# Moving the direction masks and the threshold's verdict of a top-k search from VectorE to GpSimd

**Profiler page.** The page is one execution under the profiler, slowest core; times in us unless marked ns, Lnnn a source line. Parts: engine busy times, 40 slices in busy tenths (PEclk is TensorE's granted clock), DMA queues, the critical chain, the costliest instruction groups (busy, mean ns, idle before and its releaser), DMA issues. The chain is left out here.

```text
span 4165.5 us, 54025 instructions
## 1 busy us (share of the span) xinstructions
PE 3328.5 (80%) x15624; PEld 1554.3 (37%) x15864; DVE 3184.1 (76%) x6410; ACT 2684.5 (64%) x4577; POOL 1282.4 (31%) x3980
## 2 busy tenths in 40 slices
PE   6999947887688777886876688888777888887997
PEld 3444423333233333332333233333333333333444
DVE  4666759888888798887887888888688898883333
ACT  1222228888588688886886788888688888882111
POOL 1222224322133543222344332333443223341000
PEclk9999968999899889998997899999879999998998
DMA  3111220000010110000001000010110000002221
GB/s 115 65 64 64 79 58 17 11 9 9 7 21 15 25 27 12 9 8 15 16 20 35 12 10 10 10 21 12 24 30 13 10 7 10 13 16 95 76 76 46
DMA packets 221736, 123.85 MB, mean 30 GB/s; under 512 B 188164, under 2 KB 206852, under 8 KB 221316
## 3 DMA queue, kind: packets, MB, share of 16 engines
q1 hardware_dynamic: 221316, 119.36, 10.2%
HBM read 76.28 MB, written 42.99 MB: 29 GB/s over the span
## 5 line engine op out<-in xcount | busy, mean ns | idle before, releaser
L903 PE MATMUL banks<-pT,v_sb 128*65 128x512 f32 x2176 | 1177.8, 625 | 26.5 <-ACT oT L1007 25.1
L992 ACT ACTIVATE pT<-banks 128x512 f32<-128x512 f32 x1088 | 635.6, 592 | 503.1 <-PE banks L875 495.8
L850 PE MATMUL banks<-k_sb,q_sb 128*128 128x512 bf16 (+3 forms) x1188 | 470.1, 396 | 336.6 <-DVE sc L1136 298.8
L1136 DVE TENSOR_SCALAR_CACHE_REDUCE sc<-banks 128x1024 f32<-128x1024 f32 (+7 forms) x768 | 673.9, 903 | 41.5 <-PE banks L855 30.0
L1163 DVE MAX8 near<-keys 128x8 f32<-128x256 f32 (+14 forms) x480 | 653.5, 1361 | 16.5
L983 ACT ACTIVATE junk<-sc,t_all 128x256 fp8e4<-128x256 f32 (+14 forms) x480 | 599.4, 1249 | 34.2 <-DVE sc L1136 32.4
L983 ACT ACTIVATE junk<-sc,tt 128x256 fp8e4<-128x256 f32 (+14 forms) x480 | 597.0, 1246 | 4.1 <-POOL tt L1047 4.1
L983 ACT ACTIVATE junk<-sc,tiny 128x256 fp8e4<-128x256 f32 (+14 forms) x480 | 595.3, 1246 | 0.9 <-DVE sc L1148 0.8
L852 PE MATMUL banks<-k_sb,q_sb 96*128 96x512 bf16 (+3 forms) x1280 | 497.1, 399 | 89.6 <-DVE sc L1136 84.4
L869 PE MATMUL banks<-q_sb,k_sb 128*128 128x512 bf16 x940 | 380.8, 405 | 175.3 <-DVE mk L1277 85.4
L875 PEld LDWEIGHTS banks<-eye,mk 128*128 128x128 bf16 x4352 | 356.2, 102 | 294.9 <-issue 61.6
(11 more groups left out here) (230 smaller groups left out, 4342.7 us busy)
## 6 DMA issues: line engine op xcount, KB each, us to landing
q_sb<-scratch_qk SPq DMA_DIRECT2D x896, 32.0 KB, 1.9
scratch_qk<-parts SPq DMA_DIRECT2D x16, 960.0 KB, 3.7
a_x<-in_x SPq DMA_DIRECT2D x16, 512.0 KB, 4.3
scratch_x<-a_x SPq DMA_DIRECT2D x16, 512.0 KB, 3.0
scratch_attn<-o_sb SPq DMA_DIRECT2D x128, 64.0 KB, 1.6
c_xn<-scratch_attn SPq DMA_DIRECT2D x16, 512.0 KB, 3.6
c_x<-scratch_x SPq DMA_DIRECT2D x16, 512.0 KB, 4.5
out<-c_x SPq DMA_DIRECT2D x16, 512.0 KB, 2.6
```

Source lines behind the costliest of these rows:

```text
L850: nc.tensor.matmul(r_slot(n)[:, j:j + wj], q_sb[:, p % QS, 0, h, :], k_sb[:, group[p] % 2, 0, col:col + wj], start=True, stop=False)
L903: nc.tensor.matmul(psum[0:VP, 6, :], v_sb[:, group[p] % 2, kb, :], pT[:, n % PTS, :], start=(kb == 0), stop=(kb == blocks[p] - 1)).then_in ...
L992: nc.scalar.activation(pT[:, tn % PTS, :], psum[:, 4 + n % 2, :], ACT.Exp, scale=SCALE)\
L1136: v.tensor_scalar(sc[:, p % SCS, h, c * CHUNK:c * CHUNK + w], r_slot(n)[:, 0:w], 0.0, None, ALU.add, ALU.max, accum_out=mx[:, p % 4, c, h: ...
```

**Timings so far.**

| | us |
|---|---|
| time, median of 3 runs | 4169.12 (4164.02 to 4169.69) |
| time of the profiled execution itself | 4167.25 |
| its span | 4165.5 |
| busy in the span: TensorE, VectorE, ScalarE, GpSimd | 3328.5, 3184.1, 2684.5, 1282.4 |
| busy in the attention stage, 640 to 3560 us, in the same order | 2293.64, 2469.72, 2318.56, 1023.44 |
| TensorE's weight loads (scores) waiting for VectorE's evacuations | 480.5 in 242 waits |
| its matmuls (scores) waiting for the same | 298.8 in 104 waits |
| GpSimd's second update waiting for ScalarE's signs | 766.4 in 100 waits |

**Reference program.**

```python
draft = einsum(qr, kr) + causal                       # 32 heads, 2048 x 2048
_, draft_indices = top_k(draft, num_remain)           # num_remain = max(128, 2048 - int(2048*0.9)) = 205
mask = full(neg); mask[draft_indices] = 0.0
attn = softmax(einsum(qr, kr) / sqrt(32) + mask + causal)
out = einsum(attn, v) @ Wo.T
```

**Modification.** The side of each head and query was found by VectorE (`directions`): a comparison gives 0 or 1, which is shifted and or-ed to one of two bit patterns. Now GpSimd subtracts a bound that is lower by a half, multiplies by 4 and clamps the result between two floating-point numbers whose bits are the same two patterns. The verdict, two operations of VectorE, becomes three of GpSimd (`judge`), placed after `fold` in its order. The constant table gets one more column.

```diff
+FLIP_LOW, FLIP_BOTH = 2.0 ** -63 - 2.0 ** -87, 2.0 - 2.0 ** -23
...
+        tab[r, TAB_HALF] = 2 * k - width - 0.5
...
 def selectors(p):                                       # GpSimd
     pool.wait_ge(sm["sign"], sign_no[p, 2, REP - 1] + 1)
...
+    link(gp.tensor_scalar(side[:, :], sgn[:, p % 3, 2, :], b.tab[:, tile_of[p], TAB_HALF:TAB_HALF + 1], 4.0,
+                          ALU.subtract, ALU.mult))
+    gp.tensor_scalar(turns[:, p % 2, :], side[:, :], FLIP_LOW, FLIP_BOTH, ALU.max, ALU.min)\
+        .then_inc(sm["turn"], 1)
     link(gp.tensor_scalar(d, sgn[:, p % 3, 2, :], b.tab[:, tile_of[p], TAB_TURN:TAB_TURN + 1], None,
                           ALU.subtract))
...
+def judge(p):                                           # GpSimd
+    pool.wait_ge(sm["dk"], chosen[p + 1])
+    if p >= 2 and chosen[p - 1]:
+        pool.wait_ge(sm["flagged"], chosen[p - 1])
+    signs, product = (low[:, j, :] for j in range(2))
+    link(gp.tensor_scalar(signs, dk[:, p % 2, 1, :], 1.0, None, ALU.min))
+    link(gp.tensor_tensor(product, signs, dk[:, p % 2, 0, :], ALU.mult))
+    gp.tensor_scalar(bad[:, p % 2, :], product, 0.0, None, ALU.is_le).then_inc(sm["bad"], 1)
...
         if here(j + 1):
             fold(j + 1)
+        if searching(j):
+            judge(j)
         if searching(j + 2):
             first_update(j + 2)
...
-def directions(p):                                      # VectorE
-    dve.wait_ge(sm["sign"], sign_no[p, 2, REP - 1] + 1)
-    link(v.tensor_scalar(dirn[:, :], sgn[:, p % 3, 2, :], b.tab[:, tile_of[p], TAB_TURN:TAB_TURN + 1],
-                         None, ALU.is_ge))
-    link(v.tensor_scalar(flip[:, :], dirn[:, :], 29, 0x1FFFFFFF, ALU.logical_shift_left,
-                         ALU.bitwise_or))
-
 def nearest(p, h):
+    if h == 0:
+        dve.wait_ge(sm["turn"], chosen[p + 1])
+    flip = turns[:, p % 2, :].bitcast(I32)
...
 def choose(p):
...
     v.tensor_reduce(dk[:, p % 2, :, :], pick[:, :, :, :], AX.X, ALU.add).then_inc(sm["dk"], 1)
-    dve.wait_ge(sm["dk"], chosen[p + 1])
-    link(v.scalar_tensor_tensor(verdict[:, :], dk[:, p % 2, 1, :], 1.0, dk[:, p % 2, 0, :], ALU.min, ALU.mult))
-    v.tensor_scalar(bad[:, p % 2, :], verdict[:, :], 0.0, None, ALU.is_le).then_inc(sm["bad"], 1)
...
-                    if searching(j):
-                        directions(j)
```

More of the change, by code:

```diff
@@ L45 @@
 WINDOW = 7
-(TAB_Z, TAB_SLOPE, TAB_K, TAB_COUNT, TAB_OPEN, TAB_INVN, TAB_TURN, TABS) = range(8)
+(TAB_Z, TAB_SLOPE, TAB_K, TAB_COUNT, TAB_OPEN, TAB_INVN, TAB_TURN, TAB_HALF, TABS) = range(9)
 GAP = 2.0 ** -19
+FLIP_LOW, FLIP_BOTH = 2.0 ** -63 - 2.0 ** -87, 2.0 - 2.0 ** -23
 U = 3
@@ L741, in phase_b @@
         sel = sb("sel", [P, 2, 2, REP, 8])
-        dirn = sb("dirn", [P, REP], I32)
-        flip = sb("flip", [P, REP], I32)
+        side = sb("side", [P, REP])
+        turns = sb("turns", [P, 2, REP])
+        low = sb("low", [P, 2, REP])
         near = sb("near", [P, REP, 8])
@@ L746, in phase_b @@
         dk = sb("dk", [P, 2, 2, REP])
-        verdict = sb("verdict", [P, REP])
         bad = sb("bad", [P, 2, REP], BF16)
@@ L762, in phase_b @@
         psum = b.psum
-        sm = semaphores(nc, ctx, "fill rs evac sign t1 t2 df sel key dk top bad flagged flg mask go st ex pv ot otr norm mf "
+        sm = semaphores(nc, ctx, "fill rs evac sign t1 t2 df turn sel key dk top bad flagged flg mask go st ex pv ot otr norm mf "
                         "vchain pchain", "b")
@@ L1167, in choose @@
                     bits = near[:, :, :].bitcast(I32)
-                    link(v.tensor_tensor(bits, bits, wide(flip[:, :]), ALU.bitwise_xor))
+                    link(v.tensor_tensor(bits, bits, wide(turns[:, p % 2, :].bitcast(I32)), ALU.bitwise_xor))
                     link(v.tensor_scalar(bits, bits, 2, None, ALU.logical_shift_left))
@@ L1205, in fall_back @@
                         dist = one_js[:, 1:2]
-                        u, m, low, mid = (eq[:, j, :] for j in range(4))
+                        u, m, under, mid = (eq[:, j, :] for j in range(4))
                         then(v.tensor_copy(one_js[:, :], js[:, p % 2, :, head].rearrange("p j o -> p (j o)")))
-                        then(v.tensor_copy(turn, flip[:, head]))
+                        then(v.tensor_copy(turn, turns[:, p % 2, head].bitcast(I32)))
                         then(v.tensor_scalar(z0.bitcast(I32), s.bitcast(I32), 2, turn, ALU.logical_shift_right,
@@ L1221, in fall_back @@
                         then(v.tensor_scalar(u, u, GAP, None, ALU.subtract))
-                        then(v.tensor_tensor(low, m, u, ALU.mult))
-                        then(v.tensor_tensor(low, low, n16[:, :], ALU.mult))
+                        then(v.tensor_tensor(under, m, u, ALU.mult))
+                        then(v.tensor_tensor(under, under, n16[:, :], ALU.mult))
                         then(v.tensor_tensor(mid, m, n16[:, :], ALU.mult))
```

**Effect.** Change in run time: +0.61%.

| | us | ratio to before |
|---|---|---|
| time after, median of 4 runs | 4192.28 (4186.51 to 4197.38) | 1.0061, 95% interval 1.0043 to 1.0078 |
| time before, on the same occasion | 4166.69 (4164.02 to 4169.69) | |
| the profiled execution after: time, span | 4186.51, 4184.4 | |

The change makes the kernel slower by 0.6%, some 25 us, although VectorE does less. First the busy times of the page after: engine, busy us, share of the span, instructions.

What follows compares the result with a forecast made beforehand. No engine was taken as full; the attention loop per pair, through last sign and first key, was the bound. +26 us, -17 at best and some +5 to 10 summed to about +14: 4181 us, range 4145 to 4212.

Steps and rivals of the forecast that it cites:

- The loop runs through the first key: Attention stage: whatever lies between ScalarE's last sign and VectorE's first key is on the loop in most pairs.
- The price of the handover: Last sign to first key: two GpSimd operations plus about 0.05 us handover start the key some 0.27 us later.
- 97 pairs at full price, +26 us: The later first key costs +26 us over the 97 of 120 searched pairs where VectorE waited for the sign.
- The saving of up to 17 us in pairs where VectorE is late: In the other 23 pairs VectorE saves both stretches, 0.76 us: -17 us at best.
- the verdict's 0.27 us: Two verdict operations leave VectorE before the differences, 0.27 us; in 97 pairs mostly lost in its sign wait.
- The second update delayed by the operations ahead of it, +5 to 10 us: GpSimd's two more operations delay the second update about 0.7 us where already last, as in 27 waits of the differences.
- The verdict before the end of normalisation in wide tiles, later in narrow ones: GpSimd's verdict should come before normalisation ends in wide tiles, later in narrow ones; no separate size given.
- The sum: All terms of the attention stage together: about +14 us, giving 4181 us; slower given a chance of 0.50.
- The strongest rival: Masks and flag pace most pairs; earlier differences save 0.27 us in 120 pairs or more, near 4140 us; faster: 0.28.

**Why the prediction was right in its direction, and which of its terms were off.**

**The cause.** The kernel is slower because the first key operation of a pair starts 0.30 us later after ScalarE's last sum of signs: two GpSimd operations now lie between them where two VectorE operations lay. With the directions alone moved to GpSimd the kernel took 4183.5 us for 4168.1 before, 0.34% more; with nothing moved and only one small VectorE operation of 0.23 us added at that place it took 4180.5 us, 0.28% more. With the verdict alone moved it took 4166.2 us for 4168.1, which is no difference by its interval. So the delay at this place costs time whichever engine makes it, and taking 36 us of work off VectorE elsewhere gives none back. By an estimate from the added operation, 12.3 us for a first key that comes 0.27 us later (median of 120 pairs), the 0.31 us of the directions and the 0.04 us by which the key itself is longer would cost some 16 us, as they do; so nothing else about GpSimd is needed to explain this part of the loss, 15 to 17 of 23 to 26 us. The source of the rest is not shown.

**The loop runs through the first key: right.** The prediction said that whatever lies between the last sign and the first key is on the loop in most pairs, through the evacuations that stand between the keys, TensorE's scores and the exponentials back to the next signs. The added operation shows it: VectorE waited for the signs 200.7 us with it and 203.0 without, so the delay was not taken from that wait. It was passed on in part only: VectorE did 27.4 us more work and the span grew by 11.2, and the wait for the flag shrank from 88.2 to 78.8 us.

**The price of the handover: nearly right.** It said 0.27 us per pair from rows of other operations, and 0.30 was measured at one pair (0.53 to 0.83 us), 0.31 as the median of 120. A piece was missed: the first key takes 1.00 us for 0.96, and 0.04 us more as the median of 120 pairs. It now starts just behind a GpSimd operation (2026.24, the key 2026.28), where it started just ahead of one before; that this is the reason was not tested. By the Perfetto Trace Analysis page of the Trainium skill (GPSIMD Engine Instruction) operations of GpSimd are better timed from start to start than by the reported duration; here the starts 2025.62, 2026.01 and 2026.24 agree with the reported 0.31 and 0.23 us to 0.08 us.

**97 pairs at full price, +26 us: too many.** VectorE waited for the sign in 97 pairs, and the prediction let each of them pass its delay on. The starts of the first keys show it in about half of the 48 gaps after pairs of 11 to 16 blocks (median of the 48: +0.33 us); in the other 71 the median is 0.00. The directions alone cost 15 to 17 us on two chips, not 26. Full price less the 0.49 us that VectorE saves in each of the 23 pairs where it was late (the sign was there before it), 11 us, would give 15 as well; but the operation added on VectorE saves nothing anywhere, and cost 12.3 us where full price asks for 26 (97 pairs of 0.27 us). What paces the narrower pairs was not isolated.

**The saving of up to 17 us in pairs where VectorE is late, and the verdict's 0.27 us: failed.** The verdict's saving is larger than forecast, and is worth nothing. From the start of the reduction that ends the choice to the first difference it was 2054.44 - 2053.91 = 0.53 us before and is 2068.70 - 2068.57 = 0.13 us after, so 0.40 us come off VectorE (medians of the pairs: 0.53 and 0.14). The reduction before, and then the reduction and the differences after:

```profile
2053.91 0.22 DVE L1174 TENSOR_REDUCE dk<-pick 128x8 f32<-128x64 f32 x1
```

```profile
2068.57 0.22 DVE L1187 TENSOR_REDUCE dk<-pick 128x8 f32<-128x64 f32 x1
2068.70 3.00 DVE L1165 TENSOR_SCALAR sc<-sc,tt 128x1152 f32<-128x1152 f32 x4
```

The prediction let this gain fall mostly into VectorE's wait for the sign. With the verdict alone moved that wait stayed at 202.6 us (203.0 before); the gain went into the waits for the flag (88.2 to 105.4 us) and for the second threshold (29.8 to 39.0). At another pair the wait for the second threshold, still made by GpSimd, is 0.39 us longer than with the directions alone. The differences of that pair with the directions alone moved, and then after the whole change:

```profile
2036.14 3.27 DVE L1154 TENSOR_SCALAR sc<-sc,tt 128x1280 f32<-128x1280 f32 x4 [0.37 <-POOL tt L1070]
```

```profile
2042.27 3.28 DVE L1165 TENSOR_SCALAR sc<-sc,tt 128x1280 f32<-128x1280 f32 x4 [0.76 <-POOL tt L1070]
```

**The second update delayed by the operations ahead of it, +5 to 10 us: failed.** The wait for the second threshold did grow, from 29.8 to 41.0 us, but not for that reason: with the directions alone, which put those two operations there, it was 28.1 us. It grew with the verdict's move, by which VectorE comes there some 0.4 us earlier.

**The verdict before the end of normalisation in wide tiles, later in narrow ones: failed.** It is late in tiles of middle width: TensorE waited for it in 22 pairs, 29.3 us, of which 17 have 8 to 13 blocks, 5 have 2 to 4, and none 14 to 16. At a pair of 12 blocks, in which TensorE did not have to wait, the last operation ahead of the verdict and its three operations after the whole change read

```profile
2013.02 0.80 POOL L1086 TENSOR_TENSOR mm<-less,mm 128x4 bf16<-128x4 f32 x1
2013.90 0.79 POOL L1114 TENSOR_SCALAR low<-dk 128x4 f32<-128x4 f32 x1
2014.77 0.20 POOL L1115 TENSOR_TENSOR low<-low,dk 128x4 f32<-128x4 f32 x1
2015.06 0.97 POOL L1116 TENSOR_SCALAR bad<-low 128x4 bf16<-128x4 f32 x1
```

beside VectorE's differences, normalisation and first mask

```profile
2011.07 3.54 DVE L1165 TENSOR_SCALAR sc<-sc,tt 128x1408 f32<-128x1408 f32 x4 [0.76 <-POOL tt L1070]
2014.52 0.18 DVE L1293 RECIPROCAL rec<-banks 128x4 f32<-128x4 f32 x1
2014.73 0.29 DVE L1296 TENSOR_TENSOR o_sb<-banks,rec 128x128 f32<-128x128 f32 x1
2014.94 1.01 DVE L1287 TENSOR_SCALAR mk<-sc,dk 128x1536 bf16<-128x1536 f32 x1
```

An operation on four numbers per partition takes 0.20 us by itself and 0.8 to 0.97 beside a difference or a mask: the verdict is done at 2016.03, 1.0 us after the normalisation at 2015.02. It also starts late, at 2013.90, though the choice ended at 2010.31, for it stands behind the second update and the fold in GpSimd's order. The SBUF — State Buffer page of the Trainium skill (Who interferes with whom) names a pair of ports that GpSimd shares with VectorE; when VectorE works in a mode that uses both pairs, as it says tensor_scalar can, whoever comes first holds the shared pair for its whole operation. The trace agrees: each of the slow operations ends some 0.08 us after the end of one of VectorE's four differences or of its mask. This lateness may be the source of the 7 us (plus or minus 3) by which the whole change is slower than the directions alone: the wait for the flag is 108.1 us with both and 80.5 with the directions alone. But with the verdict alone the flag was waited for 105.4 us at no cost, no run took that lateness away with the verdict still on GpSimd, and the traced executions of the two kernels differ by only 0.6 to 1.9 us, so this part is argued and not shown.

**The sum.** +14 us was forecast as +26, -17 and +5, and 23 to 26 us were measured: about 15 of them are the directions, 6 to 7 come from having both, and the verdict's saving that was to pay for them counts for nothing. That the forecast came within 12 us is partly luck: its first term was some 10 us too high, the saving it took off did not come, and the cost of having both was not in it. **The strongest rival**, that the masks and the flag pace most pairs and the earlier differences count everywhere, asked for a gain from the verdict alone, which gave 1.9 us of medians within its noise.

**What to carry to other kernels.**

When work is moved between engines to relieve the busiest one, read first what ended that engine's last wait ahead of the place. Here VectorE sat waiting for ScalarE just before the moved operations, so their length in time counted and not their engine's load; an engine with a slower start and an extra handover makes that stretch longer (0.83 us for 0.53). The saving elsewhere counts only if what the engine waits for next can come earlier as well.

**What the runs showed of the hardware.**

- GpSimd took up the same sum of signs at 2011.56 where VectorE did at 2011.42, 0.14 us earlier, and handed its result to VectorE within 0.05 us (its last operation ended at 2026.24, the key started at 2026.28).
- The GpSimd operations of 128x4 shown here take 0.20 to 0.31 us by themselves, and most of them 0.7 to 0.97 us beside VectorE's differences and masks. The other way, VectorE's first key, which now starts 0.04 us behind one of them, takes only 0.04 us longer (1.00 us for 0.96).
